# One kernel of two layers on one core: a reciprocal, two normalisations and a store change places in the mixing stage

## The chip, the core and the metric

The kernel runs on one core of a Trainium2 chip. A core has a matrix engine (TensorE, PE in the profile, with its weight loads as PEld), a vector engine (VectorE, DVE), a scalar engine (ScalarE, ACT), a general engine (GpSimd, POOL) and a queue that here issues all transfers (SyncE, SP). Every engine works through its own list of instructions in order; between engines there are semaphores. The metric is the time of one execution on the device in microseconds (us), as the median of several runs.

## What is computed

The reference is a memory-and-attention layer, and a gated feed-forward layer behind it, each with a residual and a normalisation. What matters here is the part behind attention, for 4 x 1024 rows of 256 numbers:

```
y = o @ Wo.T
y = jax.nn.gelu(y @ ffW1.T + ffb1) @ ffW2.T + ffb2
out = y[:, NPERSIST + Tt:, :]
newQ = (out @ Wqkv.T)[..., :D]
return out * _mem_read(newQ, pf)
...
x = _layernorm(x + _L0_attn_ref(x, ...), axis=-1)
x = _layernorm(x + _L0_ffn_ref(x, ...), axis=-1)
```

`_mem_read` is a small network of two layers (256 to 128 to 256) with a SiLU between, and `_layernorm` subtracts the mean over the 256 numbers and divides by the root of the variance plus 1e-5.

## The kernel before

The kernel goes through a scan (the memory's training), projections, attention, the **mixing stage** and the feed-forward stage. The mixing stage computes the lines above from `o` to the first normalisation, up to `x1`. Data lie with the 256 features along partitions (two halves, m = 0 and 1) and 512 rows of x along the free axis. There are NT = 8 tiles of 512 rows.

Matmuls take fp32r operands in two parts: ScalarE writes the high part, VectorE subtracts it from the full value and writes the low part (a "cut", `mix_low`, line 1987), and three products are summed. The order of the groups of matmuls is a list, `MIX`, made by `mix_order()`; TensorE, ScalarE and VectorE all follow it. For tile i it reads:

- `o` (i, 0): the second layer of the MLP, first half, 24 matmuls over the eight hidden blocks of tile i; `mean` (i-1): the mean of the residual of the tile before, by a matmul with 1/256; `o` (i, 1): the second half;
- `f` (i+1, 0 and 1): the first layer of the next tile, hidden blocks 0 and 1, 6 matmuls each; `var` (i-1): the mean of squares; `z` (i): the memory's first layer;
- `f` (i+1, 2 to 4), `r` (i, 0 and 1): the memory's second layer, 3 matmuls each; `f` (i+1, 5 to 7).

A group takes the PSUM bank that the group eight places back had, and so waits until that one has been read out. In the names of the profile the low and high parts of the hidden blocks stand in `q_stack`, their full values in `v_aug`, the parts of the input and of `out` in `k_stack`, and the attention's output, its softmax sums and x in `mix_in`.

Around the normalisation of x1 the following lines matter:

- `deviations_of(i)` (VectorE, line 2013) subtracts the mean from `res` into `dev`. There is one `dev`, so it waits for `x1_done` of the tile before, that is, until GpSimd has read the old one.
- `squares_of(i)` (ScalarE, 1699), `sum_squares(i)` (VectorE, 2019), `var` on TensorE, `standard(i)` (ScalarE, 1706, between two table loads), and `invert_std(i)`, the reciprocal of the deviation (VectorE, 1993), which waits for `standard(i)` and for `x1_done` of the tile before.
- `normalise_x(i)` (GpSimd, 1004): two products `x1 = dev * rstd`, which wait for the reciprocal and until `x1` of the tile before is stored.
- `normalise_o(i)` (GpSimd, 994): four products of the attention's output with the reciprocals of its softmax sums, which VectorE makes a quarter at a time (`invert_sums`, 1973), the last one behind z.
- SP stores x1 (`store_x1`, 838), loads the next inputs (795, 792) and x (798), and at the stage's end the weights of the feed-forward stage (858).

Before the change VectorE's reciprocal of tile i-1 stands right behind the cut of z of tile i:

```
elif kind == "z":
    mix_low(kind, i, m, [t[:, 0, :] for t in hz_p], z_full)
    if i:
        invert_std(i - 1)
    if i + 2 < NT:
        invert_sums(i + 2, 3)
```

Of the kernel before, what the change touches and what calls it, by code (L numbers as in the profile page):

```python
# [25 lines left out]
NT = B * T // TILE  # L26
# [285 lines left out]
def build(nc, xT, WqkvT, Wq, param0, PT, WaT, mix_w0, ffw0, cols0, x_tile, out_tile):  # L312
# [16 lines left out]
    with ctx:  # L329
# [290 lines left out]
        def _(sp):  # L620
# [167 lines left out]
            def tile(t, i):  # L788
                return t[bass.ds(i, 1)].rearrange("o p m n -> (o p) m n")
# [7 lines left out]
            def load_x(i):  # L797
                sp.dma_start(x_in, tile(x_tiles, i)).then_inc(xin_loaded, 16)

            def next_o(i):  # L800
                sp.wait_ge(o_step, O_PIECES * i)
                load_l(i)
                sp.wait_ge(o_lo, i)
                load_o(i)
# [31 lines left out]
            def store_x1(i):  # L836
                sp.wait_ge(x1_done, KD * (i + 1))
                sp.dma_start(tile(x1_tiles, i), x1[:, :, :]).then_inc(x1_stored, 16)
# [4 lines left out]
            for i in range(NT):  # L843
                if i + 2 < NT:
                    next_o(i + 2)
                if i == NT - 1:
                    sp.wait_ge(x1_stored, 16 * 2)
                    sp.wait_ge(o_lo, NT)
                    sp.dma_start(o_in, tile(x1_tiles, 0)).then_inc(x1_loaded, 16)
                if i:  # L850
                    store_x1(i - 1)
                if i + 1 < NT:
                    sp.wait_ge(res_done, KD * (i + 1))
                    load_x(i + 1)

            def load_rest(n):
                first, last = ((AT_H1, AT_H2), (AT_H2, AT_W3), (AT_W3, AT_W1))[n]
                sp.dma_start(ffw_rest["ghd"[n]][:, :, :].bitcast(F32), ffw_dram[0][:, :, first:last]).then_inc(rest_loaded[n], 16)

            sp.wait_ge(mix_ready, MIX_AT[("o", NT - 1, KD - 1)] + 1)  # L860
            load_rest(0)

            def load_x1(i):
                sp.dma_start(x1_in[:, :, :], tile(x1_tiles, i)).then_inc(x1_loaded, 16)
# [49 lines left out]
        def _(pool):  # L914
# [74 lines left out]
            def normalise_o(i):  # L989
                pool.wait_ge(l_inverted, L_PIECES * (i + 1))  # L990
                pool.wait_ge(o_loaded, 16 * (i + 1))
                for n in range(O_PIECES):
                    at = slice(n % 2 * SUB, (n % 2 + 1) * SUB)
                    nc.gpsimd.tensor_tensor(o_in[:, n // 2, at], o_in[:, n // 2, at], l_in[:, n // 2, at], ALU.mult).then_inc(o_step, 1)
# [5 lines left out]
            def normalise_x(i):  # L1000
                pool.wait_ge(rstd_done, i + 1)
                pool.wait_ge(x1_stored, 16 * (i + 1))
                for m in range(KD):
                    nc.gpsimd.tensor_tensor(x1[:, m, :], dev[:, m, :], rstd[:, :], ALU.mult).then_inc(x1_done, 1)

            normalise_o(1)
            for i in range(NT):
                if i:
                    normalise_x(i - 1)
                if i + 2 < NT:  # L1010
                    normalise_o(i + 2)
            normalise_x(NT - 1)


# [1 line left out]
        def _(pe):  # L1016
# [125 lines left out]
            def take_max(par, ti, m):  # L1142
                hl, qt, _, first, w, _ = MAX_CHUNKS[ti][m]
                q0 = ti * TILE + qt * P
                rows = slice(HEAD_ROWS * (hl % 2), HEAD_ROWS * (hl % 2 + 1))
                nc.tensor.matmul(chunk_ps[(ti, m)][:, 0:w], q_stack[par][rows, hl // 2, q0:q0 + P], k_stack[par][rows, hl // 2, first:first + w],  # L1146
                                 start=True, stop=True).then_inc(max_ready, 1)
# [648 lines left out]
        def _(dve):  # L1796
# [172 lines left out]
            def invert_sums(i, n):  # L1969

                at = slice(n % 2 * SUB, (n % 2 + 1) * SUB)
                dve.wait_ge(l_loaded, 16 * (i + 1))
                nc.vector.reciprocal(l_in[:, n // 2, at], l_in[:, n // 2, at]).then_inc(l_inverted, 1)

            def cut_o(i):
                dve.wait_ge(o_hi, i + 1)
                nc.vector.tensor_tensor(o_p[1], o_in, o_p[0].bitcast(F32), ALU.subtract).then_inc(o_lo, 1)

            def mix_psum(kind, i, m):
                n = MIX_AT[(kind, i, m)]  # L1980
                dve.wait_ge(mix_ready, n + 1)
                return ps[:, mix_bank(n), :]

            def mix_low(kind, i, m, dst, src):
                n = MIX_AT[(kind, i, m)]
                dve.wait_ge(mix_hi, MIX_CUT[n])
                nc.vector.tensor_tensor(dst[1], src, dst[0].bitcast(F32), ALU.subtract).then_inc(mix_dve, 1)

            def invert_std(i):
                dve.wait_ge(mix_act, i + 1)  # L1990
                if i:
                    dve.wait_ge(x1_done, KD * i)
                nc.vector.reciprocal(rstd[:, :], std[:, :]).then_inc(rstd_done, 1)

            def cut_x1(i, src=x1_in[:, :, :]):
                dve.wait_ge(x1_hi, i + 1)
                nc.vector.tensor_tensor(x1_p[1][:, :, :], src, x1_p[0][:, :, :].bitcast(F32), ALU.subtract).then_inc(x1_lo, 1)
# [6 lines left out]
            def deviations_of(i):  # L2004
                mean = mix_psum("mean", i, 0)
                dve.wait_ge(res_done, KD * (i + 1))
                if i:
                    dve.wait_ge(x1_done, KD * i)
                else:
                    for ti in range(HALVES):  # L2010
                        dve.wait_ge(o_stored[ti], 16 + 16 * N_O * UNITS)
                for k in range(KD):
                    nc.vector.tensor_tensor(dev[:, k, :], res[:, k, :], mean, ALU.subtract).then_inc(dev_done, 1)
                dve.wait_ge(dev_done, KD * (i + 1))
                dve.sem_inc(mix_dve, 1)

            def sum_squares(i):
                dve.wait_ge(sq_done, KD * (i + 1))
                nc.vector.tensor_tensor(sq[:, 0, :], sq[:, 0, :], sq[:, 1, :], ALU.add).then_inc(sq_summed, 1)

            for kind, i, m in MIX[:MIX_AT[("mean", NT - 1, 0)]]:
                if kind == "f":
                    mix_low(kind, i, m, [t[:, m, :] for t in g_p], full[(i * KF + m) % len(full)])
                    if i == 0 and 2 <= m < 2 + L_PIECES:
                        invert_sums(1, m - 2)
                    if 0 < i < NT - 1 and m == 0:
                        invert_sums(i + 1, 2)
                    if m == KF - 1 and i + 1 < NT:
                        cut_o(i + 1)
                elif kind == "o":  # L2030
                    if m == KD - 1 and i:
                        sum_squares(i - 1)
                    mix_low(kind, i, m, [t[:, m, :] for t in out_p], out_sb[:, m, :])
                    if (i, m) == (NT - 1, KD - 1):
                        cut_x1(0, o_in)
                    if i + 2 < NT:
                        invert_sums(i + 2, m)
                elif kind == "z":
                    mix_low(kind, i, m, [t[:, 0, :] for t in hz_p], z_full)
                    if i:  # L2040
                        invert_std(i - 1)
                    if i + 2 < NT:
                        invert_sums(i + 2, 3)
                elif kind == "r":
                    if m == 0:
                        dve.wait_ge(xin_loaded, 16 * (i + 1))
                    nc.vector.scalar_tensor_tensor(out=res[:, m, :], in0=mix_psum(kind, i, m), scalar=b2_p[m], in1=out_sb[:, m, :],
                                                   op0=ALU.add, op1=ALU.mult).then_inc(mix_dve, 1)
                    if m == KD - 1:
                        dve.wait_ge(mix_dve, MIX_GIVEN[MIX_AT[("r", i, m)]])  # L2050
                        for k in range(KD):
                            nc.vector.tensor_tensor(res[:, k, :], res[:, k, :], x_in[:, k, :], ALU.add).then_inc(res_done, 1)
                        dve.wait_ge(res_done, KD * (i + 1))
                        nc.vector.tensor_tensor(res_sum[:, :], res[:, 0, :], res[:, 1, :], ALU.add).then_inc(res_summed, 1)
                elif kind == "mean":
                    deviations_of(i)
# [127 lines left out]
```

## Time and profile before

| | |
|---|---|
| time, median of 3 runs | 2530.85 us (2530.74 to 2539.74) |
| the profiled execution's own time | 2535.49 us |
| its span, first to last instruction | 2533.7 us |
| TensorE busy | 2406.2 us, 95% of the span |
| VectorE busy | 1679.4 us, 66% |
| ScalarE busy | 1515.4 us, 60% |
| GpSimd busy | 254.8 us, 10% |
| mean granted TensorE clock | 0.987 |

The granted clock is the share of TensorE's full clock that the chip let it have. Times in the timelines count from the span's start. The mixing stage lies between about 1600 and 1870 us, the feed-forward stage behind it. A row of a timeline gives the start, the duration (of all, where several equal instructions are merged, marked xN), engine and line, the operation with its output and inputs, and in brackets the idle time of that engine before it with the instruction that ended it.

### The profile page before, as it was taken

Reading aid. Unit: us, or ns where it says so; the run is one execution under the profiler, and the core shown is the slowest. Engines: PE = TensorE matmul, PEld = TensorE weight load, DVE = VectorE, ACT = ScalarE, POOL = GpSimd, SP = SyncE. Lnnn points to the kernel's source line nnn. Section 1 sums busy time; section 2 is a strip of 40 time slices with the busy share of each in tenths; the row PEclk is TensorE's granted clock in tenths of the full one; section 3 lists DMA queues with packets and bytes.
Section 4 is the critical chain, followed back from the end, with each engine's and each line's share of the span. In section 5 each row is a group of like instructions: output and inputs, shape, how many; then the busy total and the mean of one; then the engine's idle time right before and its main releaser. Section 6 shows DMA issues by size and latency. Waiting matters only on the chain. (4 is left out here: it accounts for less than half of the span.)

```text
span 2533.7 us, 41841 instructions
## 1 busy us (share of the span) xinstructions
PE 2406.2 (95%) x15798; PEld 1464.1 (58%) x15798; DVE 1679.4 (66%) x3268; ACT 1515.4 (60%) x1908; POOL 254.8 (10%) x356
## 2 busy tenths in 40 slices
PE   7998999999999999999999999988989999999997
PEld 4567664444444444444444443666668888888886
DVE  3555678888888888888888886577644244433442
ACT  3334347777777777777777778766644344434442
POOL 5220000010010110100100103122100000000000
PEclk9999999999999999999999999999999999999998
DMA  4557860111101111011111011211140000000000
GB/s 172 207 204 275 322 235 28 58 58 54 41 23 58 58 54 58 10 55 58 58 54 40 24 58 43 88 67 67 42 184 9 17 25 25 25 0 25 25 17 9
DMA packets 80351, 185.60 MB, mean 73 GB/s; under 512 B 11506, under 2 KB 31474, under 8 KB 73458
## 3 DMA queue, kind: packets, MB, share of 16 engines
q1 hardware_dynamic: 80180, 183.32, 20.5%
q8 instruction: 108, 1.77, 0.3%
q14 instruction: 63, 0.52, 0.1%
HBM read 106.72 MB, written 76.04 MB: 72 GB/s over the span
## 5 line engine op out<-in xcount | busy, mean ns | idle before, releaser
L1620 ACT ACTIVATE probs<-ps 128x1024 f32<-128x1024 f32 (+3 forms) x960 | 892.6, 939 | 296.1 <-PE ps L1241 284.7
L1894 DVE TENSOR_REDUCE cmax<-ps 128x1 f32<-128x512 f32 (+4 forms) x1408 | 731.7, 569 | 132.5 <-PE ps L1146 132.5
L1266 PE MATMUL ps<-probs,v_aug 128*32 128x256 f32 (+2 forms) x6656 | 549.0, 401 | 3.4 <-ACT o_st L1627 1.0
L1146 PE MATMUL ps<-k_stack,q_stack 64*128 64x512 f32 (+4 forms) x1920 | 483.0, 391 | 42.7 <-DVE cmax L1894 23.7
L1241 PE MATMUL ps<-q_stack,k_stack 64*128 64x512 f32 (+2 forms) x1920 | 455.0, 467 | 1.3 <-ACT probs L1620 1.1
L1241 PEld LDWEIGHTS ps<-q_stack,k_stack 64*128 64x128 f32 x1920 | 181.8, 184 | 361.2 <-issue 239.1
L1146 PEld LDWEIGHTS ps<-k_stack,q_stack 64*128 64x128 f32 x1920 | 292.5, 186 | 148.4 <-DVE cmax L1894 76.4
L1891 DVE CUSTOM_DVE_ANT_0 masked<-ps,mask_qk 128x512 bf16<-128x512 f32 x512 | 333.1, 688 | 42.4 <-PE ps L1146 29.2
L1770 ACT ACTIVATE full<-ps,cols 128x512 f32<-128x512 f32 x128 | 88.0, 688 | 280.1 <-PE ps L1397 280.1
L1266 PEld LDWEIGHTS ps<-probs,v_aug 128*32 128x32 f32 x6656 | 132.0, 108 | 197.1 <-issue 160.4
L972 POOL TENSOR_SCALAR_AFFINE_SELECT probs<-probs 128x256 f32<-128x256 f32 x256 | 104.4, 408 | 1187.8 <-ACT probs L1620 1187.8
L1397 PE MATMUL ps<-a_hi,ffw_h 128*128 128x512 f32 x512 | 201.9, 394 | 0.5 <-DVE full L2078 0.5
L1397 PE MATMUL ps<-a_lo,ffw_h 128*128 128x512 f32 x512 | 199.2, 389 | 0.0
L1397 PE MATMUL ps<-b_hi,ffw_h 128*128 128x512 f32 x512 | 199.2, 389 | 0.0
L1397 PE MATMUL ps<-b_lo,ffw_h 128*128 128x512 f32 x512 | 199.2, 389 | 0.0
L2089 DVE TENSOR_TENSOR a_lo<-full,a_hi 128x512 fp32r<-128x512 f32 x64 | 44.3, 692 | 177.5 <-ACT a_hi L1771 177.5
L2089 DVE TENSOR_TENSOR b_lo<-full,b_hi 128x512 fp32r<-128x512 f32 x64 | 44.2, 691 | 155.4 <-ACT b_hi L1771 148.1
L1397 PEld LDWEIGHTS ps<-a_hi,ffw_h 128*128 128x128 f32 x512 | 96.1, 188 | 22.6 <-issue 2.6
L1397 PEld LDWEIGHTS ps<-a_lo,ffw_h 128*128 128x128 f32 x512 | 96.1, 188 | 21.1 <-issue 1.4
L1397 PEld LDWEIGHTS ps<-b_hi,ffw_h 128*128 128x128 f32 x512 | 96.1, 188 | 19.9
L1397 PEld LDWEIGHTS ps<-b_lo,ffw_h 128*128 128x128 f32 x512 | 96.1, 188 | 19.9
L1397 PE MATMUL ps<-x_hi,ffw_first 128*128 128x512 f32 x256 | 104.6, 409 | 2.5 <-ACT std L1706 2.4
(225 smaller groups left out, 2813.9 us busy)
## 6 DMA issues: line engine op xcount, KB each, us to landing
k_stack<-k_hi SPq DMA_DIRECT2D x32, 544.0 KB
ffw_in<-ffw SPq DMA_DIRECT2D x8, 1408.0 KB, 8.8
ffw_hi<-ffw_hi_st SPq DMA_DIRECT2D x8, 1408.0 KB, 4.8
ffw_lo<-ffw_lo_st SPq DMA_DIRECT2D x8, 1408.0 KB, 5.7
k_stack<-k_lo SPq DMA_DIRECT2D x16, 544.0 KB
v_in<-v_rows SPq DMA_DIRECT2D x16, 544.0 KB, 7.3
q_stack<-q_hi SPq DMA_DIRECT2D x32, 256.0 KB
ffw_h<-ffw_hi SPq DMA_DIRECT2D x2, 4096.0 KB, 19.3
```

The source lines that it names most:

```text
L972: nc.gpsimd.affine_select(out=p_t, in_=p_t, compare_op=ALU.is_ge, fill=0.0, base=0, pattern=[[0, PAIR], [1, P]], channel_multiplier=-1).th ...
L1146: nc.tensor.matmul(chunk_ps[(ti, m)][:, 0:w], q_stack[par][rows, hl // 2, q0:q0 + P], k_stack[par][rows, hl // 2, first:first + w], start= ...
L1241: mm = nc.tensor.matmul(dst[:, at:TILE], k_stack[par][rows, pair, k * P:(k + 1) * P], q_stack[par][rows, pair, q0 + at:q0 + TILE], start=T ...
L1266: mm = nc.tensor.matmul(po_ps[VW * hl:VW * (hl + 1), at:upto], v_aug[par][:, k, VW * hl:VW * (hl + 1)], p_t, start=s == 0, stop=s == len(E ...
L1397: mm = nc.tensor.matmul(ps[:, plan6.bank(slot), :], w, x, start=k == 0, stop=k == len(pairs) - 1)
L1620: nc.scalar.activation(probs[:, n % NP_SLOTS, :, first:TILE], score_ps(b, pair)[:, :, first:TILE], ACT.Exp, scale=SCALE).then_inc(exp_done, 1)
L1770: nc.scalar.activation(full6[:, m % 2, :], p, ACT.Gelu, scale=scale[:, m:m + 1])
L1891: nc.vector.tensor_tensor_reduce(out=masked[:, hl % 2, 0:w], in0=chunk, in1=mask_qk[:, TILE - w:TILE], scale=1.0, scalar=-3e38, op0=ALU.ad ...
L1894: nc.vector.tensor_reduce(dst, chunk, AX.X, ALU.max).then_inc(max_taken, 1)
L2089: nc.vector.tensor_tensor(dst[1][:, m, :], full6[:, m % 2, :], dst[0][:, m, :].bitcast(F32), ALU.subtract).then_inc(ffn_dve, 1)
```

## The change

- VectorE's reciprocal of the deviation of tile i-2 now stands ahead of the cut of tile i's second layer, first half (for i from 2 on); only in the last tile is one left behind z, that of tile 6.
- GpSimd multiplies the next input before it normalises x1, no longer the other way round.
- SP stores x1 one tile later, and the store of tile 6 comes behind the first load of feed-forward weights.

```
-                if i:
-                    store_x1(i - 1)
+                if i >= 2:
+                    store_x1(i - 2)
...
             load_rest(0)
+            store_x1(NT - 2)
...
             for i in range(NT):
+                if i + 2 < NT:
+                    normalise_o(i + 2)
                 if i:
                     normalise_x(i - 1)
-                if i + 2 < NT:
-                    normalise_o(i + 2)
...
                 elif kind == "o":
+                    if m == 0 and i >= 2:
+                        invert_std(i - 2)
                     if m == KD - 1 and i:
                         sum_squares(i - 1)
...
                     mix_low(kind, i, m, [t[:, 0, :] for t in hz_p], z_full)
-                    if i:
+                    if i == NT - 1:
                         invert_std(i - 1)
```

VectorE's list behind z in a middle tile, before (`hz_lo` is z's cut, `mix_in` the reciprocal of sums, `q_stack` the cuts of f2 to f4, `res` the residual):

```order
L1987 TENSOR_TENSOR hz_lo<-v_aug,hz_hi 128x512 [waits mix_hi]
L1993 RECIPROCAL rstd<-std 128x512 [waits x1_done,mix_act]
L1973 RECIPROCAL mix_in<-mix_in 128x256 [waits l_loaded]
L1987 TENSOR_TENSOR q_stack<-v_aug,q_stack 128x512 [waits mix_hi] x3
L2047 SCALAR_TENSOR_TENSOR res<-ps,param,out_sb 128x512 [waits mix_ready,xin_loaded]
```

The same place after the change (lines are one or a few higher):

```order
L1988 TENSOR_TENSOR hz_lo<-v_aug,hz_hi 128x512 [waits mix_hi]
L1974 RECIPROCAL mix_in<-mix_in 128x256 [waits l_loaded]
L1988 TENSOR_TENSOR q_stack<-v_aug,q_stack 128x512 [waits mix_hi] x3
L2050 SCALAR_TENSOR_TENSOR res<-ps,param,out_sb 128x512 [waits mix_ready,xin_loaded]
L2050 SCALAR_TENSOR_TENSOR res<-ps,param,out_sb 128x512 [waits mix_ready]
```

The reciprocal `rstd` has left this place; the rest keeps its order.

VectorE's list from the end of the first layer to the deviations, before (`q_stack` f5 to f7, then the next input's cut, and with `out_sb` the cut of the second layer's first half):

```order
L1987 TENSOR_TENSOR q_stack<-v_aug,q_stack 128x512 [waits mix_hi] x3
L1977 TENSOR_TENSOR k_stack<-mix_in,k_stack 128x1024 [waits o_hi]
L1987 TENSOR_TENSOR k_stack<-out_sb,k_stack 128x512 [waits mix_hi]
L1973 RECIPROCAL mix_in<-mix_in 128x256 [waits l_loaded]
L2013 TENSOR_TENSOR dev<-res,ps 128x512 [waits x1_done,res_done,mix_ready]
```

And after:

```order
L1988 TENSOR_TENSOR q_stack<-v_aug,q_stack 128x512 [waits mix_hi] x3
L1978 TENSOR_TENSOR k_stack<-mix_in,k_stack 128x1024 [waits o_hi]
L1994 RECIPROCAL rstd<-std 128x512 [waits x1_done,mix_act]
L1988 TENSOR_TENSOR k_stack<-out_sb,k_stack 128x512 [waits mix_hi]
L1974 RECIPROCAL mix_in<-mix_in 128x256 [waits l_loaded]
L2014 TENSOR_TENSOR dev<-res,ps 128x512 [waits x1_done,res_done,mix_ready]
```

The reciprocal now stands between two cuts, two instructions ahead of the deviations, and the deviations wait for `x1_done`, which GpSimd gives after the reciprocal.

SP's list at the stage's end, before (`x_tiles<-x` is the store of x1, `ffw_h<-ffw_hi` the load of 4 MB of weights):

```order
L798 DMA mix_in<-x_tile 128x2x512 [waits res_done]
L849 DMA mix_in<-x_tiles 128x2x512 [waits o_lo,x1_stored]
L838 DMA x_tiles<-x 128x2x512 [waits x1_done]
L858 DMA ffw_h<-ffw_hi 128x8x1024 [waits mix_ready]
L906 TENSOR_LOAD general [waits general_ready]
```

And after:

```order
L849 DMA mix_in<-x_tiles 128x2x512 [waits o_lo,x1_stored]
L838 DMA x_tiles<-x 128x2x512 [waits x1_done]
L858 DMA ffw_h<-ffw_hi 128x8x1024 [waits mix_ready]
L838 DMA x_tiles<-x 128x2x512 [waits x1_done]
L906 TENSOR_LOAD general [waits general_ready]
```

The store ahead of the weights is that of tile 5 after the change; that of tile 6 follows the weights.

## Rows read from the trace of the kernel before

**Rows 1.** Windows, TensorE alone: stretch, its length, busy (instructions), granted clock, DMA share, GB/s.

```profile
1657.40:1818.20 160.80, 142.36 (x560) 0.96 0.17 59
...
1702.60:1706.00 3.40, 3.34 (x13) 1.00 0.83 296
1735.10:1738.50 3.40, 3.40 (x7) 0.51 0.80 292
```

**Rows 2.** Timeline of TensorE: its waits in one step, and one of the last step.

```profile
1720.91 0.50 PE L1338 MATMUL ps<-hz_hi,mem_w_hi 128*128 128x512 f32 x1 [0.46 <-DVE hz_lo L1987]
...
1727.34 0.73 PE L1358 MATMUL ps<-q_stack,mix_w_hi 128*128 128x512 f32 x2 [0.67 <-DVE q_stack L1987]
...
1733.61 0.73 PE L1358 MATMUL ps<-q_stack,mix_w_hi 128*128 128x512 f32 x2 [2.57 <-DVE q_stack L1987]
...
1829.50 0.73 PE L1358 MATMUL ps<-q_stack,mix_w_hi 128*128 128x512 f32 x2 [2.01 <-DVE q_stack L1987]
```

**Rows 3.** Timeline of VectorE: the reciprocal of the deviation in five of the tiles.

```profile
1657.35 3.34 DVE L1993 RECIPROCAL rstd<-std 128x512 f32<-128x512 f32 x1
...
1689.82 3.34 DVE L1993 RECIPROCAL rstd<-std 128x512 f32<-128x512 f32 x1
...
1720.77 3.34 DVE L1993 RECIPROCAL rstd<-std 128x512 f32<-128x512 f32 x1
...
1818.18 3.35 DVE L1993 RECIPROCAL rstd<-std 128x512 f32<-128x512 f32 x1
...
1848.22 3.35 DVE L1993 RECIPROCAL rstd<-std 128x512 f32<-128x512 f32 x1
```

**Rows 4.** Timeline of VectorE: one step behind the reciprocal, up to the deviations.

```profile
1724.03 1.69 DVE L1973 RECIPROCAL mix_in<-mix_in 128x256 f32<-128x256 f32 x1
1725.64 3.93 DVE L1987 TENSOR_TENSOR q_stack<-v_aug,q_stack 128x512 fp32r<-128x512 f32 x3
...
1732.87 1.89 DVE L1987 TENSOR_TENSOR q_stack<-v_aug,q_stack 128x512 fp32r<-128x512 f32 x3
1734.67 1.22 DVE L1977 TENSOR_TENSOR k_stack<-mix_in,k_stack 128x1024 fp32r<-128x1024 f32 x1
1738.00 0.69 DVE L1987 TENSOR_TENSOR k_stack<-out_sb,k_stack 128x512 fp32r<-128x512 f32 x1 [2.10 <-ACT k_stack L1724]
1738.61 1.75 DVE L1973 RECIPROCAL mix_in<-mix_in 128x256 f32<-128x256 f32 x1
1740.27 1.22 DVE L2013 TENSOR_TENSOR dev<-res,ps 128x512 f32<-128x512 f32 x2
```

**Rows 5.** Timeline of GpSimd: products of x1, normalisation of the next input, products beside cuts.

```profile
1724.19 2.55 POOL L1004 TENSOR_TENSOR x<-dev,rstd 128x512 f32<-128x512 f32 x2 [24.27 <-DVE rstd L1993]
1726.69 4.18 POOL L994 TENSOR_TENSOR mix_in<-mix_in 128x256 f32<-128x256 f32 x4
...
1821.61 3.30 POOL L1004 TENSOR_TENSOR x<-dev,rstd 128x512 f32<-128x512 f32 x2 [25.88 <-DVE rstd L1993]
```

**Rows 6.** Timeline of ScalarE: squares, table load, z's high part, f2's and f3's first activations.

```profile
1709.85 1.15 ACT L1699 ACTIVATE sq<-dev 128x512 f32<-128x512 f32 x2 [3.56 <-DVE dev L2013]
...
1715.38 1.28 ACT L1595 ACT_TABLE_LOAD   x1
...
1719.45 0.68 ACT L1733 ACTIVATE hz_hi<-ps,param 128x512 fp32r<-128x512 f32 x1
...
1721.55 0.67 ACT L1714 ACTIVATE v_aug<-ps,cols 128x512 f32<-128x512 f32 x1
...
1722.69 0.69 ACT L1714 ACTIVATE v_aug<-ps,cols 128x512 f32<-128x512 f32 x1
```

**Rows 7.** Timelines at the stage's end: SP's store and load, and VectorE's wait.

```profile
1854.67 0.38 SPq L838 DMA_DIRECT2D x_tiles<-x  x1
1855.10 3.20 SPq L858 DMA_DIRECT2D ffw_h<-ffw_hi  x2
...
1873.63 3.59 SPq L838 DMA_DIRECT2D x_tiles<-x  x1
...
1885.18 1.29 DVE L2089 TENSOR_TENSOR b_lo<-full,b_hi 128x512 fp32r<-128x512 f32 x2 [7.37 <-DMA x_tiles<-x]
```

## Prediction

> **What bounds the kernel now.** I read the page first: TensorE is busy for most of the span, so a change to VectorE's order pays only where TensorE waits for VectorE. Then the windows over the mixing stage, one row per stretch: from 1657.40 to 1818.20 TensorE works 142.36 of 160.80 us, so 18.4 us are idle, and the granted clock is 0.96 there [rows 1]. The stretch holds five equal steps of one tile each, from the reciprocal of the deviation in one tile to the same in the next. Then TensorE's timeline, which names every wait inside a step: 0.46 us before the r product (for z's low cut), 0.67 us at the first matmul of the second layer's first group (for the cut of f2, whose PSUM bank it takes) and 2.57 us inside that group (for the cut of f5) [rows 2]. Together 3.70 us, five times 18.5 us: all of the idle time. VectorE is the one that is late, and its timeline shows why [rows 3, 4]: from 1720.77 on it has no pause: reciprocal of the deviation 3.34 us, last quarter of the next softmax sums 1.69, cuts of f2 to f4 3.93, then r, the residual and its sum, until the cut of f5 starts at 1732.87. TensorE resumes at 1733.61. The reciprocal delays everything behind it, and nothing behind it needs its result.
>
> The steps are not equally long. The reciprocals start at 1657.35, 1689.82, 1720.77, ... 1818.18, 1848.22 [rows 3]: 32.47 us, then 30.95 us, and five steps in 160.83 us, 32.17 on average. The difference is TensorE's clock: after the long wait that ends at 1733.61 the granted clock is 0.51 for 3.4 us (the lower of its two levels, 1.2 GHz), after the same wait one step earlier it stays 1.00 [rows 1]. So a step with the long wait costs 30.95 us, and about 1.5 us more where the clock falls behind it.
>
> **The change, part by part.** *Reciprocal moved.* 3.26 us (1720.77 to 1724.03) leave the stretch between z's cut and f5's cut in the steps of tiles 1 to 6, and come back behind the cut of the next input, ahead of the cut of the second layer's first half. VectorE is idle there for 2.10 us now [rows 4], so the same work is not simply cheaper or dearer: TensorE's waits shrink to the point where another chain is late. That chain is a ring through VectorE, GpSimd and ScalarE, because the deviations of one tile overwrite the buffer that the previous tile's normalisation reads. I add it up from one cut of f5 to the next:
> - cuts of f5 to f7, 1732.87 to 1734.67: 1.80; cut of the next input: 1.22 [rows 4].
> - the moved reciprocal 3.34, 0.08 until GpSimd starts (1724.11 to 1724.19), and its two products: 2.55 us with little beside them, 3.30 us where VectorE's cuts run beside both [rows 3, 5]. So 5.97 to 6.72. Under them lie the cut of the second layer's first half (0.69) and a reciprocal of sums (1.75) [rows 4], which are done sooner. One cut of 0.69 us now meets the first product: I take 6.25, nearer to the row without company.
> - deviations 1.22, then ScalarE's squares 1.15 and the handover: 2.41 [rows 4, 6].
> - ScalarE goes on in its order: the second layer's second half, f0 and f1, three pairs of activations with 1.14 from pair to pair (1721.55 to 1722.69) and 0.1 at the end: 3.52. Then table load, standard deviation, table load, z: 1715.38 to 1720.13, 4.75 [rows 6].
> - behind z, a table load and f2's pair until its high part is there: 1720.14 to about 1722.80, with the handover 2.70 [rows 6]. VectorE's own way there, z's cut and the last reciprocal of sums, is 2.4, so ScalarE is later.
> - from the cut of f2 to the cut of f5, 1725.64 to 1732.87: 7.23 [rows 4]. GpSimd's normalisation of the next input runs beside these cuts today and will again; today its neighbour at the first cut is a product of 512, then it is one of 256, which could take 0.4 off.
>
> Sum: 1.80 + 1.22 + 6.25 + 2.41 + 3.52 + 4.75 + 2.70 + 7.23 = 29.88, with a few handovers of some hundredths 30.0 us; bounds 29.2 (products 2.55, 0.4 off the cuts) and 30.5 (products 3.30). So of the 3.26 us moved only about 1 us is gained against a step at full clock: the reciprocal leaves one chain and enters another.
>
> GpSimd's product beside a VectorE cut is where a rule speaks against the change: in the trace two products take 3.30 us beside cuts and 2.55 without [rows 5]. The Trainium skill, page "SBUF — State Buffer", section "Who interferes with whom", says that a VectorE instruction with two SBUF inputs and a GpSimd instruction that reads SBUF exclude each other, the second one waiting until the first is done. By that the first product would wait out the whole cut, some 0.6 us, the ring would be 30.3 and the time about 2519 instead of 2517; this trace agrees as to the direction.
>
> *The clock.* Where do TensorE's waits go? Today a step is 30.95 with 3.70 of waits, so 27.25 of work; in a ring of 30.0 there are 2.75 of waits left. The one before r: today TensorE comes to r 18.25 - 0.46 = 17.79 us after it resumed at f5's cut one step earlier (1720.91 - 1702.66, the latter 30.95 before 1733.61). In the ring, z's cut is done 1.80 + 1.22 + 6.25 + 2.41 + 3.52 + 4.75 + 0.69 = 20.64 after f5's cut starts, 19.9 after TensorE resumes (0.74 later). With about 0.4 lost before the variance and 0.4 before z, TensorE comes at 18.6: a wait of 1.3 us. That leaves about 0.65 at f5's cut. Waits of 0.67 are never followed by the lower clock here, one of 2.01 (at 1829.50) and most of 2.57 are [rows 1, 2]. 1.3 lies between, nearer to 0.67: I take it that the clock holds. That is worth 32.17 - 30.95 = 1.2 us a step.
>
> So five steps: 160.83 - 5 x 30.0 = 10.8 us.
>
> *The last step*, from tile 6's reciprocal to tile 7's, 30.04 us [rows 3]: the wait of 2.01 at 1829.50 goes, with the lower clock behind it. But in the last tile nothing stands between the second layer and the variance, so the reciprocal of tile 5, its products, deviations and squares, now ahead of that variance, make TensorE wait there. Between 0 (all of it given back) and 3.3 (none): I take 2.5, towards the upper end, since the reciprocals of sums (1.69 to 1.75), the input's cut (1.22) and the next tile's first two hidden blocks are missing from that step [rows 4]. Behind it the reciprocal of tile 6 stays where it is.
>
> *GpSimd's swap.* The normalisation of the next input starts behind the last reciprocal of sums and no longer behind two products: 2.55 us earlier. It ends at 1730.87 now [rows 5], under ScalarE's f5 to f7, so it gains nothing, and it is needed so that it doesn't wait for the later reciprocal. What the products lose is their slack: today nobody wants them before the deviations at 1740.27 [rows 4], 13.5 us after they end; then the deviations wait for them.
>
> *Stores.* The store of x1 waits on SP's queue for the products of the tile two back, which end in the second layer's first group; behind it on SP stands only the load of the next x, which waits for the residual about 20 us later. Cost 0. At the end the 4 MB load of the first feed-forward weights no longer stands behind the store of tile 6 (1854.67) and starts earlier [rows 7]; the store then goes out behind it, and the products of tile 7, whose own store is issued 19 us later, at 1873.63, come late enough to find that buffer free. VectorE's 7.37 us wait for the last store, ended at 1885.18 [rows 7], can only become shorter, and TensorE's work there is the feed-forward stage, which doesn't wait for it. I put 0 on both, with 1 us either way.
>
> **Sum.** 10.8 + 2.5 = 13.3 us. The profiled execution took 2535.49 us, so 2522 for its like; against the median of 2530.85, 2517.5, which I round to 2517. The profiled one is 4.6 us above the median, within what the three runs spread.
>
> **Rivals.** A measurement of this kernel can tell about 0.5%, 12.7 us, from no change: below 2518.2 is faster.
> - *The ring is shorter*: products near 2.55 and the cuts of f2 to f4 0.4 quicker, 29.2. 5 x 2.97 + 3 = 18 us: 2513. For: the products' company is one cut only. Against: no row shows the cuts beside these halves from the start.
> - *GpSimd becomes the bound*: products 3.30, ring 30.5, nothing from the last step: 5 x 1.7 = 8.4, 2522. For: the row at 1821.61. Against: there both products had company.
> - *The clock still falls once a step* behind the wait before r: up to 1.5 us on the ring, of which the remaining 0.65 of wait absorbs a part, so 31.1. 5 x 1.1 + 1.5 = 7 us: 2524. For: no row shows a wait between 0.67 and 2.01 in these steps.
> - *The clock falls twice a step*, behind the two waits around the variance and behind that before r: 30.0 + 3.1 = 33.1 instead of 32.17, 4.7 us more over five steps, and 2 back in the last: 2533.5, slower than before. It decides from the point where a wait under 1 us, twice within 1.5 us, is enough. Against: 0.46 and 0.67 in today's steps are not.
>
> **How the numbers follow.** Forecast 0.45, shorter ring 0.15, GpSimd 0.15, clock once 0.19, clock twice 0.06. Faster by over 0.5%: most of the forecast (its own bounds reach over the line), all of the shorter ring and a little of the others, 0.56; slower 0.02 to 0.06, I say 0.05; within 0.5% the rest, 0.39. The range 2511 to 2526 takes in both bounds of the ring with the spread of runs below, and the clock falling once above.
>
> **What would show it.** Right: steps of 30.0 us, the wait of 2.57 gone, a wait of 1 to 1.6 before r whose releaser is z's cut, waits under 0.6 before the variance and z, granted clock 1.00 from 1660 to 1815, deviations that wait for GpSimd's products. Wrong: steps over 30.5, a granted clock under 1 behind r, or a wait at f5's cut of over 1 us, which would say that something else kept VectorE from it.

## The result and the profile after

| | before | after |
|---|---|---|
| time, median of 12 runs each | 2532.80 us (2528.43 to 2539.74) | 2529.55 us (2525.72 to 2532.10) |
| the profiled execution's own time | 2535.49 us | 2529.38 us |
| its span | 2533.7 us | 2527.7 us |
| from the r product of tile 1 to that of tile 6 (five steps) | 160.84 us | 146.98 us |
| from that of tile 6 to that of tile 7 (the last step) | 30.03 us | 35.24 us |

After to before is 0.9978 [0.9968, 0.9989] with its 95% interval, and the medians differ by 3.25 us: 0.1 to 0.2% faster, within the 0.5% that the prediction called no change, and outside its range of 2511 to 2526. The five steps did what was forecast and more. The last step, which was to become 2.5 us shorter, became 5.2 us longer.

TensorE's timeline of the kernel after: the waits of two middle steps, then those of the last step.

```profile
1681.14 1.13 PE L1339 MATMUL ps<-sq,mean_w 128*128 128x512 f32 x2 [0.47 <-DVE sq L2020]
...
1689.37 0.50 PE L1339 MATMUL ps<-hz_hi,mem_w_hi 128*128 128x512 f32 x1 [1.29 <-DVE hz_lo L1988]
...
1710.54 1.13 PE L1339 MATMUL ps<-sq,mean_w 128*128 128x512 f32 x2 [0.47 <-DVE sq L2020]
...
1718.77 0.50 PE L1339 MATMUL ps<-hz_hi,mem_w_hi 128*128 128x512 f32 x1 [1.28 <-DVE hz_lo L1988]
...
1806.95 0.50 PE L1339 MATMUL ps<-hz_hi,mem_w_hi 128*128 128x512 f32 x1 [1.29 <-DVE hz_lo L1988]
...
1826.64 1.13 PE L1339 MATMUL ps<-sq,mean_w 128*128 128x512 f32 x2 [2.04 <-DVE sq L2020]
...
1832.89 2.05 PE L1339 MATMUL ps<-k_stack,memz_hi 128*128 128x512 f32 x4 [5.12 <-issue]
...
1838.89 1.22 PE L1339 MATMUL ps<-k_stack,memz_lo 128*128 128x512 f32 x2 [3.95 <-issue]
...
1842.19 0.80 PE L1339 MATMUL ps<-hz_hi,mem_w_hi 128*128 128x512 f32 x1 [0.38 <-DVE hz_lo L1988]
```

The first five rows answer to [rows 2]: the waits of 2.57 and 0.67 us are gone, what is left is 1.29 before r, for z's cut, and 0.47 before the variance. The r products stand 29.40 us apart. The last four rows are the loss. In the last tile TensorE waits 2.04 for the sum of squares and then twice, 5.12 and 3.95 us, for nothing that the profile names ("issue"). In the trace of before the rows that answer to them are these:

```profile
1841.88 1.18 PE L1338 MATMUL ps<-k_stack,memz_hi 128*128 128x512 f32 x4 [1.23 <-DVE k_stack L1987]
...
1845.05 1.22 PE L1338 MATMUL ps<-k_stack,memz_lo 128*128 128x512 f32 x2 [1.99 <-issue]
```

VectorE and GpSimd in a middle step after, where [rows 4, 5] stand before:

```profile
1700.87 3.35 DVE L1994 RECIPROCAL rstd<-std 128x512 f32<-128x512 f32 x1
1704.13 0.63 DVE L1988 TENSOR_TENSOR k_stack<-out_sb,k_stack 128x512 fp32r<-128x512 f32 x1
1704.68 1.74 DVE L1974 RECIPROCAL mix_in<-mix_in 128x256 f32<-128x256 f32 x1
1707.29 1.28 DVE L2014 TENSOR_TENSOR dev<-res,ps 128x512 f32<-128x512 f32 x2 [0.87 <-POOL x L1005]
...
1720.69 3.35 DVE L1988 TENSOR_TENSOR q_stack<-v_aug,q_stack 128x512 fp32r<-128x512 f32 x3 [0.31 <-ACT q_stack L1716]
```

```profile
1704.30 2.86 POOL L1005 TENSOR_TENSOR x<-dev,rstd 128x512 f32<-128x512 f32 x2 [9.06 <-DVE rstd L1994]
```

The deviations wait 0.87 us for GpSimd's products, so the ring is closed where the working closed it. TensorE's windows over the five steps and over the end of the last one (columns as in [rows 1]):

```profile
1660.00:1807.00 147.00, 137.39 (x561) 1.00 0.19 65
...
1827.70:1844.80 17.10, 7.65 (x17) 0.50 0.56 224
```

Full clock in all five steps; but from within the first of the two "issue" waits of the last tile on 17.1 us at half of it (before, 6.8 us from 1844.22 on).

The spans differ by 6.08 us: the five steps give 13.86, the last step takes 5.21, what lies ahead of the stage took 2.48 longer in this execution (the r product of tile 1 starts at 1659.97, before at 1657.49; nothing ahead of it is changed), and what lies behind the last step takes 0.09.

The view of DMA from 1824 to 1842 us shows what is new beside the last tile:

```profile
q1 hardware_dynamic: 1312, 4.72, 68.3%
q8 instruction: 2, 0.03, 0.7%
...
ffw_h<-ffw_hi SPq DMA_DIRECT2D x1, 4096.0 KB, 14.2
```

The 4 MB load is issued at 1824.63 and lands at about 1838.8, so it is in flight through both "issue" waits. That it lands within 0.1 us of the end of the second one is chance: in e2 below the wait ends 5.8 us before the load lands.

Ahead of the two waits TensorE's own list has a branch on a flag that the kernel computed earlier; behind it stand the z of the last tile, the rest of that tile and the feed-forward stage. The branch took 5.93 us (before 3.55). The two packets of queue 8 are instructions, 16 KB each. That they are TensorE's is read from their times: in each of the ten kept traces such a packet starts inside this branch, and the branch ends 1.5 us after it has landed. In after the first one starts 3.42 us after the branch, before 0.96. The two start at 1830.21 and 1836.39, 6.18 us apart; before, with no load beside them, at 1839.13 and 1842.83, 3.70 apart.

### The profile page after: what moved, and what is told of

It is laid out like the page before. It is cut to its first block and busy times, and to the rows that moved or that the text cites. A ratio compares the mean times of both kernels' runs of the same rounds, so it can differ in the third digit from the quotient of the medians.

```text
span 2527.7 us, 41841 instructions
## 1 busy us (share of the span) xinstructions
PE 2401.2 (95%) x15798; PEld 1460.2 (58%) x15798; DVE 1674.9 (66%) x3268; ACT 1512.7 (60%) x1908; POOL 256.2 (10%) x356
```

## The experiments

Two theories of the lost time stood against each other, and one question beside them. **A**: the early load holds up the code that TensorE fetches at its branch and behind it. **B**: the reciprocal, products, deviations and squares of tile 5, now ahead of the last tile's variance, are the loss. The question was why the median gained 3 us where the profile showed 6, and the steps 14.

### e1: the store first, the load where it was

```
+            store_x1(NT - 2)
             sp.wait_ge(mix_ready, MIX_AT[("o", NT - 1, KD - 1)] + 1)
             load_rest(0)
-            store_x1(NT - 2)
```

> The changed kernel with one thing undone: SP stores x1 of tile 6 ahead of the first 4 MB load of feed-forward weights again, as before the change. Theory A (the early load delays the fetch of TensorE's code at the branch into the last tile's end): the two waits for 'issue' around z of tile 7, 5.12 and 3.95 us in the changed kernel, fall to 2 us or less each, the step from r of tile 6 to r of tile 7 falls from 35.2 to 27 to 29 us, and the time lies 6 to 8 us under the changed kernel's, ratio to before about 0.995. Theory B (the reciprocal of tile 5 ahead of the variance of tile 6 makes the last step long, by its wait of 2.04 us and the lower clock behind it): the step stays at 34 to 35 us and the time at that of the changed kernel, ratio 0.998.

Measured: 2523.42 us, 0.9959 [0.9943, 0.9976] of before; span 2518.9. Its slowest run, 2524.78, lies below the fastest of after, 2525.72, which was timed at another time. Five steps 146.97, last step 30.44. TensorE's waits in the last tile:

```profile
1822.47 1.12 PE L1339 MATMUL ps<-sq,mean_w 128*128 128x512 f32 x2 [2.05 <-DVE sq L2020]
...
1826.59 2.04 PE L1339 MATMUL ps<-k_stack,memz_hi 128*128 128x512 f32 x4 [3.00 <-issue]
...
1829.92 1.22 PE L1339 MATMUL ps<-k_stack,memz_lo 128*128 128x512 f32 x2 [1.28 <-issue]
```

5.12 and 3.95 became 3.00 and 1.28, 4.79 us less, and the last step is 4.80 shorter. The two code packets are 3.55 us apart again, the branch takes 3.81. The wait of 2.05 for the squares stays. So A holds for 4.8 of the 5.2 us, though the first wait stays over the 2 us and the last step over the 27 to 29 that it expected.

B doesn't explain the loss, but it does explain why nothing is gained: without the early load the last step is 30.44, no shorter than the 30.03 of before. The records of the branch show how. Before, it begins at 1838.17, while TensorE still has matmuls to run until 1840.6, and it is over at 1841.71, 0.1 us ahead of VectorE's cut that ends TensorE's wait of 1.23. In e1 it stands in TensorE's list behind the wait for the squares, begins at 1822.62 as that wait ends, and nothing covers it: 3.00 us are seen.

### e2: the early load alone, in the kernel before

```
-                if i:
+                if i and i < NT - 1:
                     store_x1(i - 1)
...
             load_rest(0)
+            store_x1(NT - 2)
```

> The kernel before with one thing added: the store of tile 6 comes behind the first 4 MB load, so that the load starts as soon as the last second layer is done. Reciprocal and GpSimd's order as before. Theory A: the last step grows from 30.0 to about 35 us by TensorE's waits for 'issue', the five steps before it stay at 32.2 on average, the time is about 5 us longer, ratio 1.002. Theory B: the last step stays at 30.0 and the ratio is 1.000.

Measured: 2535.85 us, 1.0011 [0.9997, 1.0026]; span 2534.7. The last step is 31.48, against 28.86 in the execution of the kernel before whose clock also held in the five steps (b_look3 below) and 29.88 to 30.35 in the others; A expected about 35. From its end to the end of the kernel it is 687.74, against 685.39 to 685.84 in four executions of the kernel before. That these 2 us are the load's isn't shown: after has the same load and 685.48, e5 hasn't and 687.29. Its waits:

```profile
1838.15 1.17 PE L1339 MATMUL ps<-k_stack,memz_hi 128*128 128x512 f32 x4 [1.90 <-DVE k_stack L1988]
...
1843.70 1.22 PE L1339 MATMUL ps<-k_stack,memz_lo 128*128 128x512 f32 x2 [4.38 <-issue]
```

Here the load goes out at 1835.41, when the first code packet is already under way (1835.34), so the branch takes 3.59 us as before (it ends the first wait: the cut that the row names was done 0.57 us earlier), and only the second wait grows, from 1.99 to 4.38; the second packet comes 5.86 us after the first. That wait ends at 1843.70, the load lands at 1849.51. The mechanism is there without the moved reciprocal, and it lengthens the wait that lies beside the load. By the timed runs alone the load's cost in this kernel is unclear, as the interval includes none.

### e3: a quarter of the load early

```
-            load_rest(0)
+            load_rest(0, slice(0, 2))
             store_x1(NT - 2)
+            load_rest(0, slice(2, SLICES))
```

> The changed kernel, with the early load cut in two: 1 MB (two of eight slices) where the 4 MB load stands, the other 3 MB behind the store of tile 6. Theory A: 1 MB at the 400 GB/s of that load takes under 3 us and is over before or just as TensorE asks for its code, so the waits for 'issue' fall to 3 us or less for the first and 2 for the second, the last step to 28 to 31 us, the time 4 to 8 us under the changed kernel's. Theory B: 35 us and no gain.

Measured: 2522.31 us, 0.9963 [0.9947, 0.9979]; last step 31.22, with waits of 3.88 (A expected 3 or less) and 1.17 us:

```profile
1830.18 2.04 PE L1340 MATMUL ps<-k_stack,memz_hi 128*128 128x512 f32 x4 [3.88 <-issue]
...
1833.40 1.22 PE L1340 MATMUL ps<-k_stack,memz_lo 128*128 128x512 f32 x2 [1.17 <-issue]
```

The megabyte lands 5.3 us after its issue at 1823.15, so it meets the branch (4.69 us) and no longer the second wait. The loss follows the size of what is in flight: 0.8 us over e1 for 1 MB, 4.8 for 4 MB. The timed runs don't separate e3 from e1.

### Three more executions of the kernel before

No edit but a comment; the labels are b_look1 to b_look3. **C**: whether the clock falls behind the long wait differs between executions of one kernel. **D**: the early load of e2 kept it up.

> The kernel before, looked at once more. Theory C: whether TensorE's clock falls behind the wait of 2.57 us differs between executions of one kernel, because in the look with the early load (same order of the reciprocal as before) all five steps were 30.96 us at full clock, while the execution that the prediction read had four of five steps at about 32.5. Then looks at this kernel give between 0 and 4 longer steps, each step either 30.9 to 31.0 or 32.3 to 32.6 us. Theory D: the early load changed something that keeps the clock up; then this look has four longer steps again, 161 us for the five.

> The same kernel, a second look. Theory C: another number of longer steps than the other looks, anything from 0 to 4. Theory D: four longer steps, 161 us for the five.

> The same kernel, a third look. Theory C: another number of longer steps than the other looks, anything from 0 to 4. Theory D: four longer steps, 161 us for the five.

Measured, five steps and last step: 162.38 and 29.88; 162.41 and 30.35; 154.84 and 28.86. Times 2536.05, 2535.06 and 2523.6 us, one execution each. TensorE's windows over the five steps, b_look1 and then b_look3:

```profile
1656.70:1819.10 162.40, 144.02 (x561) 0.95 0.18 59
```

```profile
1652.40:1807.30 154.90, 136.44 (x561) 1.00 0.18 62
```

TensorE's wait ahead of f5 is the same in both:

```profile
1734.27 0.72 PE L1358 MATMUL ps<-q_stack,mix_w_hi 128*128 128x512 f32 x2 [2.54 <-DVE q_stack L1987]
```

```profile
1727.07 0.73 PE L1358 MATMUL ps<-q_stack,mix_w_hi 128*128 128x512 f32 x2 [2.57 <-DVE q_stack L1987]
```

Behind that wait the clock fell in 5 of 5 steps, in 5 of 5, and in none; in the execution that the prediction read, in 4; in e2, whose five steps are those of before, in none. So C holds, with up to five falls where it expected up to four: whether the clock falls there differs from execution to execution of one kernel, behind the same wait. Against the kernel before, then, the five steps gain 154.84 - 146.98 = 7.9 us in an execution without falls and 15.4 in one with all. In after, e1 and e3 no step of the five lost the clock.

### e4: the swap alone

```
-                if i:
-                    normalise_x(i - 1)
                 if i + 2 < NT:
                     normalise_o(i + 2)
+                if i:
+                    normalise_x(i - 1)
```

This is the kernel before with GpSimd's new order and nothing else.

> The kernel before with GpSimd's swap alone: the next input is normalised ahead of x1, reciprocal and stores as before. Expected if the swap gains nothing by itself: GpSimd's input normalisation starts right behind the last reciprocal of sums (about 0.1 us) and its products of x1 some 4 us later, steps of 30.9 to 31.3 us where the clock holds, and TensorE's wait at f5's cut between 2.5 and 3.0 us. If the swap is where the gain of the changed kernel's steps comes from: 29.4 us steps here too.

Measured, one execution: 2542.88 us (one of the kernel before beside it 2530.29); steps of 34.1 to 34.7, five in 171.69 us, outside what either side expected. GpSimd, VectorE and TensorE in one step:

```profile
1695.87 2.93 POOL L1004 TENSOR_TENSOR x<-dev,rstd 128x512 f32<-128x512 f32 x2
```

```profile
1695.96 3.39 DVE L2052 TENSOR_TENSOR res<-res,mix_in 128x512 f32<-128x512 f32 x2
```

```profile
1700.73 1.22 PE L1358 MATMUL ps<-q_stack,mix_w_hi 128*128 128x512 f32 x2 [4.58 <-DVE q_stack L1987]
```

The products now fall beside VectorE's two adds of the residual, which take 3.39 us there (1.29 in e5, where GpSimd isn't beside them). TensorE's wait ahead of f5 grows from 2.57 to 4.58, and the clock then falls for 6.8 us in every step. So by itself the swap costs 9 to 17 us over the five steps (171.69 beside 162.41 to 154.84), which the changed kernel doesn't pay, as its products no longer meet the adds. The other half, the moved reciprocal without the swap, wasn't tried; that GpSimd would then hold up the normalisation by waiting for the reciprocal is argued, not shown.

### e5: e1 with two buffers for the deviations

```
-        dev = sb("dev", [P, KD, TILE])
+        dev = [other_values[:, 0:KD * TILE]..., sb("dev", [P, KD, TILE])]
...
-                if i:
+                if i == NT - 1:
...
+                elif i >= 2:
+                    dve.wait_ge(x1_done, KD * (i - 1))
...
+                    if 0 < i < NT - 2:
+                        invert_std(i - 1)
```

The buffers alternate, the first one in space that the stage no longer uses; deviations wait only for products of two tiles back, and the reciprocal stands behind them.

> The version with the store ahead of the load, and a second buffer for the deviations (in the space of the second values buffer of attention, which is free by then), so that the deviations of one tile no longer wait for the products of the tile before; the reciprocal of the deviation stands behind the deviations, under ScalarE's squares (in the last tile behind the cut of the second layer's second half). If the ring through reciprocal, products, deviations and squares is what makes a step 29.4 us long in the changed kernel: steps of 28.0 to 28.5 us, no wait of VectorE for GpSimd's products, TensorE's wait before r down from 1.3 to about 0.5, time 5 to 7 us under that with the store first. If VectorE's work or ScalarE's alone sets the step: 29.4 as in the changed kernel and the same time as with the store first.

Measured: 2507.47 us (2505.14 to 2510.64), 0.9894 [0.9874, 0.9915] of before. Steps of 27.2 to 27.9, five in 137.79; last step 28.63. VectorE, then TensorE in the same step and in the last tile:

```profile
1698.02 1.22 DVE L2017 TENSOR_TENSOR v_aug<-res,ps 128x512 f32<-128x512 f32 x2
1699.46 3.35 DVE L1995 RECIPROCAL rstd<-std 128x512 f32<-128x512 f32 x1 [0.21 <-DVE v_aug L2017]
```

```profile
1705.08 1.20 PE L1340 MATMUL ps<-k_stack,memz_hi 128*128 128x512 f32 x4 [0.55 <-DVE k_stack L1989]
...
1813.18 1.16 PE L1340 MATMUL ps<-k_stack,memz_hi 128*128 128x512 f32 x4 [1.66 <-DVE k_stack L1989]
```

The ring is open: the deviations no longer wait for GpSimd, TensorE keeps one wait of about 0.55 in most steps, and the step is near the 27.25 us of work that the prediction read, shorter than the 28.0 to 28.5 expected. Buffer and place of the reciprocal were changed together; what each gives wasn't tried. The last tile has no wait for squares any more, but one of 2.57 before r. Against e1 the spans differ by 10.0 us: 9.18 from the five steps, 1.81 from the last, 0.60 ahead of the stage, less 1.60 behind it. The medians differ by 15.95; the profiled execution of e1 was the fastest of its 7 runs (2520.63) and that of e5 the slowest of its 5 (2510.64), so the other 6 us are spread between executions.

## Why the prediction was wrong, point by point

Of the 13.3 us forecast the profiled pair gave 6.1: the last step took 7.7 off (2.5 were to be gained, 5.2 were lost), the five steps added 3.1, and the stretch ahead of the stage took 2.5 more in the execution after. The medians gave 3.25. With the one store put back (e1) the time is 2523.42, inside the range.

- **The five steps: the mechanism held, and the ring was sized well.** 29.88, rounded to 30.0, was forecast, 29.40 came, inside the bounds of 29.2 to 30.5. The 0.6 lies mostly where "0.4 off the cuts" stood as a bound: f2 to f4 took 3.35 instead of 3.93 us. The products took 2.86, between the 2.55 and 3.30 shown. The wait before r was 1.29 (1.3 forecast), and none is left at f5's cut (0.65 forecast). The rule set beside this term (the Trainium skill, page "SBUF — State Buffer", section "Who interferes with whom": such instructions shut each other out) gave the first product a wait of 0.6. It took 1.61 where the first one of before took 1.29, so 0.32 longer, when the cut still had 0.46 to run; so the trace agrees, and the wait was shorter because the cut had begun first. The adds of e4, 2.10 longer beside the products, agree with it in direction. By the profiled execution the term of 10.8 us was 13.9.
- **The clock term was read from one execution.** "Worth 1.2 us a step" held for that execution, with 4 falls in five steps. It was then taken off a median of runs as though each run had them; e2 and b_look3 have none. Subtracting the profile's whole gain from the median was the unsound move: the ring's gain lies between 7.9 and 15.4 us, as the clock of the kernel before has it. That the rival in which the clock falls once a step didn't come is shown by the granted clock of 1.00.
- **Stores: "I put 0 on both, with 1 us either way" is the step that failed.** The prediction saw that the load would start earlier, asked only who waits for the load and for the store, and looked at TensorE only where VectorE waits for the last store, in the feed-forward stage. When the load now starts, TensorE is just ahead of its branch in the last tile, and then waits for its own code. The term was a loss of 4.8 us (e1 beside after). The Trainium skill, page "Runtime: NRT & Kernel Launch", section "Instruction fetch mechanics", says that a taken branch to code not yet on the engine makes it wait for a fetch of that code; the branch of 3.55 us before agrees. That a load beside it lengthens the branch to 5.93 is this case's measurement. The row to look at was in the trace of before: 1.99 us ended by "issue" in the last tile.
- **The last step's 2.5 failed too.** Without the early load it is 30.44 against 30.03, 29.88 and 30.35 of before, 28.86 where the clock held: nothing to a loss of 1.6. The wait of 2.01 went, as said, but one of 2.05 for the squares of tile 6 took its place, and the branch, which matmuls and VectorE's cut covered before, stands uncovered behind it: 3.00, where before the wait was 1.23, for VectorE. The working had a wait for the squares but not the branch that queues behind it. e5, which has no wait for the squares, gives 28.63. So the low bound of 0 was the right end.
- **Swap: "gains nothing" is right, and it was priced for one place only.** The prediction weighed the products beside a cut; beside VectorE's adds, where the swap alone puts them (e4), they make the adds 2.10 us longer and TensorE's wait 2.01 longer, with the clock falling behind it.

Five steps and last step together took 182.2 us after, and before 190.9 in the execution that the prediction read, 192.3, 192.8 and 183.7 in the others. So the change gains 1.5 to 10.5 us there, and the median's 3.3 lies between.

## What to carry to other kernels

Ask of every transfer that a change lets start earlier what else needs the DMA engines in those microseconds, and count an engine's own code among it: an idle row ended by "issue" near a branch marks the place. A wait put ahead of a branch in an engine's list delays the branch too: here a wait of 1.23 us became one of 3.00. A gain that rests on the clock is priced from several executions of the kernel before, both with the clock falling and without, and not taken in full from the median. If a moved instruction only changes which chain is late, look for the buffer that closes the chain: here the move, with the store put right, gave 9 us by the medians, and a second buffer with the reciprocal behind the deviations 16 more.

## What the runs showed of the hardware that was not expected

- A 4 MB load in flight spread two 16 KB fetches of TensorE's code from 3.1 to 3.7 us apart (before, e1, e3, e5) to 5.9 and 6.2 (e2, after). Each packet itself took 0.9 to 1.3 us in all of them, so the time goes before it starts; what holds it there wasn't tried.
- The same wait of 2.57 us is followed by the lower clock in every step of one execution and in none of another (0, 0, 4, 5 and 5 of 5). Waits of 1.28 to 1.32 us in the five steps of after, e1 and e3 never were. What decides between executions is open.
